# The last output store of an attention kernel, split by rows over two DMA queues

## The edit

`store` gets an argument `rows`. The last of the nine tiles (128 rows x 256 columns, 1 KB a row) is stored by two DMAs: rows 0 to 63 from SP's queue, rows 64 to 127 from ScalarE's. Both wait for the same `out_ready` value. The other eight stores stay on their queues.

```diff
+    LAST = len(OUT_TILES) - 1
...
-        def store(queue, n):
+        def store(queue, n, rows=slice(0, P)):
             j, start, size = OUT_TILES[n]
             at = start % BANK
-            queue.dma_start(out[start // BANK, j * P:(j + 1) * P, at:at + size],
-                            stage[:, j, start:start + size])._wait_ge(out_ready, n + 1).then_inc(out_stored, 16)
+            queue.dma_start(out[start // BANK, j * P + rows.start:j * P + rows.stop, at:at + size],
+                            stage[rows, j, start:start + size])._wait_ge(out_ready, n + 1).then_inc(out_stored, 16)
...
-            for n in range(0, len(OUT_TILES), 2):
+            for n in range(0, LAST, 2):
                 store(sp, n)
+            store(sp, LAST, slice(0, P // 2))
...
-            pool.wait_ge(out_stored, 16 * len(OUT_TILES))
+            pool.wait_ge(out_stored, 16 * (len(OUT_TILES) + 1))
...
-            for n in range(1, len(OUT_TILES), 2):
+            for n in range(1, LAST, 2):
                 store(act, n)
+            store(act, LAST, slice(P // 2, P))
```

## The computation

```python
g_x     = (g_w @ z + g_b).T            # 1024 x 256
theta_x = (theta_w @ x + theta_b).T    # 1024 x 256
phi_x   = phi_w @ z + phi_b            # 256 x 1024
W   = theta_x @ phi_x / 1024
y   = (W @ g_x).T
wy  = w_w @ y + w_b
out = bn_gamma * (wy - bn_mean) * rsqrt(bn_var + 1e-5) + bn_beta + x
```

## Baseline

| | before |
|---|---|
| time, median of 3 runs | 60.01 us (59.6 to 60.52) |
| the profiled execution's own time | 59.18 us |
| its span, first to last instruction, slowest core | 57.6 us (cores 55.7 to 57.6) |
| TensorE busy | 53.7 us (93%) |
| VectorE busy | 38.5 us (67%) |
| ScalarE busy | 29.4 us (51%) |
| granted TensorE clock, both dies | 1.000 |
| output stores, 256 KB, from issue to landing | 2.0 us (SP), 2.1 us (ScalarE) |

### Its profile

How to read it: one execution, slowest core, us unless ns; L and a number is a source line. 1 busy time by engine, 2 the same in 40 slices (tenths; PEclk the granted TensorE clock), 3 DMA queues, 4 the chain that set the end, 5 groups by cost and what they waited for, 6 DMA issues and landing times.

```text
span 57.6 us, 991 instructions; the slowest of 8 cores (55.7 to 57.6 us)
## 1 busy us (share of the span) xinstructions
PE 53.7 (93%) x306; PEld 49.1 (85%) x306; DVE 38.5 (67%) x87; ACT 29.4 (51%) x59; POOL 1.5 (3%) x7
## 2 busy tenths in 40 slices
PE   2978999999999999999999999999999999999930
PEld 2959999999999988899998899888888888888920
DVE  0008866998084599997889999963197575555550
ACT  2805517670641999999249999064499400000000
POOL 3100000000000230000000000000000000000000
PEclk9999999999999999999999999999999999999999
DMA  0289798999999998620000000000000006555555
GB/s 0 53 307 229 211 283 277 304 323 273 316 337 340 333 266 276 252 92 14 0 11 0 6 0 0 0 0 0 0 0 0 0 4 238 215 203 216 201 203 188
DMA packets 4613, 8.60 MB, mean 149 GB/s; under 512 B 640, under 2 KB 1024, under 8 KB 4608
## 3 DMA queue, kind: packets, MB, share of 16 engines
q1 hardware_dynamic: 4032, 7.62, 41.9%
q10 hardware_dynamic: 576, 0.92, 4.3%
HBM read 6.43 MB, written 2.10 MB: 148 GB/s over the span
## 4 chain that ended last, share of the span: by engine, by line
PE 88%; DMA 6%; DVE 1%; issue 0%
PE bank L602 34%; PE bank L658 19%; PE bank L625 10%; PE bank L635 9%; PE bank L629 8%; DMA ZT<-ctxT_dram 6%; PE bank L752 5%; PE bank L609 1%; PE bank L643 1%; DVE ZT L481 1%; PE bank L734 0%; PE bank L649 0%
## 5 line engine op out<-in xcount | busy, mean ns | idle before, releaser
L602 PE MATMUL bank<-Z_high,L_high 128*128 128x512 f32 (+1 forms) x36 | 10.1, 365 | 0.0
L481 DVE SCALAR_TENSOR_TENSOR ZT<-bank,scale,X 128x512 f32<-128x512 f32 (+1 forms) x9 | 6.2, 691 | 3.7 <-PE bank L602 3.7
L625 PE MATMUL bank<-Z_high 128*128 128x260 f32 (+2 forms) x32 | 8.2, 355 | 0.0
L635 PE MATMUL bank<-Z_low,Z_high 128*128 128x256 f32 (+1 forms) x32 | 7.7, 339 | 0.0
L602 PEld LDWEIGHTS bank<-Z_high,L_high 128*128 128x128 f32 x36 | 6.6, 188 | 1.2
L629 PE MATMUL bank<-Z_high,Z_low 128*128 128x260 f32 (+2 forms) x32 | 7.0, 316 | 0.0
L602 PE MATMUL bank<-Z_high,L_low 128*128 128x512 f32 (+1 forms) x18 | 6.6, 365 | 0.0
L658 PE MATMUL bank<-X_high,thetaT_high 128*128 128x512 f32 x16 | 6.4, 402 | 0.0
L383 DVE TENSOR_TENSOR Z_low<-ZT,Z_high 128x512 fp32r<-128x512 f32 x8 | 5.4, 687 | 1.5 <-ACT Z_high L265 1.2
L625 PEld LDWEIGHTS bank<-Z_high 128*128 128x128 f32 x32 | 6.4, 223 | 0.0
L635 PEld LDWEIGHTS bank<-Z_low,Z_high 128*128 128x128 f32 x32 | 6.3, 221 | 0.0
(11 more groups left out here) (87 smaller groups left out, 93.0 us busy)
## 6 DMA issues: line engine op xcount, KB each, us to landing
ZT<-ctxT_dram SPq DMA_DIRECT2D x8, 256.0 KB, 5.8
X<-x_dram SPq DMA_DIRECT2D x8, 256.0 KB, 11.4
out_dram<-ZT SPq DMA_DIRECT2D x4, 256.0 KB, 2.0
out_dram<-ZT ACTq DMA_DIRECT2D x3, 256.0 KB, 2.1
thetaT<-theta_wT_dram SPq DMA_DIRECT2D x1, 512.0 KB, 9.6
phiT<-phi_wT_dram SPq DMA_DIRECT2D x2, 256.0 KB, 10.1
gT<-g_wT_dram SPq DMA_DIRECT2D x1, 512.0 KB, 12.9
wT<-w_wT_dram SPq DMA_DIRECT2D x1, 512.0 KB, 13.8
```

The lines of the kernel that those rows point to most:

```text
L481: nc.vector.scalar_tensor_tensor(out=stage[:, j, start:start + size], in0=bank[OUT_BANK[n]][:, 0:size], scalar=scale[:, j:j + 1], in1=X[:, ...
L602: last = nc.tensor.matmul(dst, stationary(s), moving(m), start=(n == 0 and q == 0), stop=(n == len(blocks) - 1 and q == len(PASSES) - 1))
L625: nc.tensor.matmul(dst, Z_high[:, n, i, 0:P], moving, start=(n == 0 and i not in WHOLE_LAST), stop=False)
L635: mm = nc.tensor.matmul(s_bank(i)[:, 0:s_bank(i).shape[1] - made, 0:P], Z_high[:, n, i, 0:P], Z_low[:, n, lows, :], start=False, stop=(n = ...
```

## Measured

Run time went up by 0.99%.

| | before | after |
|---|---|---|
| time, median of 20 runs each | 59.95 us | 60.46 us |
| ratio after to before | | 1.0099 (95% interval 1.005 to 1.0148) |
| span of the profiled execution, slowest core | 57.6 us | 58.9 us |
| tail: end of VectorE's last finish to the end of the span, median of 8 cores | 1.88 us | 2.39 us |
| the same, lowest and highest core | 1.79 to 2.04 us | 2.29 to 2.56 us |

The kernel is 1.0% slower, some 0.6 us: little, but clear of the noise. The ratio is that of the fast runs alone, the medians take in all 20.

What follows compares the result with a forecast made beforehand. TensorE, then VectorE's last finish, was taken to set the pace until 55.77 us, leaving only the last store's landing for the change to touch. Sum: 60.01 - 0.1 = 59.9 us, range 59.4 to 60.4.

Steps and rivals of the forecast that it cites:

- That TensorE and then VectorE set the pace up to the last store: Before the last store: TensorE's output products until 55.27 us, then VectorE's last finish (0.48 us), ending at 55.77 us.
- What can shrink is the issue (0.33 us for the whole store) and the transfer: Last store's landing, 1.7 us: bytes stay the same; only issue and transfer can shrink, start, queueing and completion are paid anew.
- The term for half a store: Last store: a 64 KB half running alone would save some 0.2 us; both together, 0.1 us.
- The estimate of 0.6 us for the whole store's data: Last store: from the busy slices of the 16 engines, its own data take roughly 0.6 us of its 1.7 us.
- That two queues would run the halves together: Last store: both halves run together, but doubling the queues doesn't double the nearly full engines, so 0.1 us is gained.
- That ScalarE's queue, with a store ahead that lands at 57.1 us, costs nothing: ScalarE's half: the neighbour issued at 55.1 us lands before the end of now, so queueing behind it should cost nothing.
- The way to the slower side that was named: ScalarE's half served only after its neighbour lands at 57.1 us, ending near 58.0 us: 60.5 us; slower by over 2%: 0.02.

## Afterwards

### Why the prediction was wrong

The prediction was 59.9 us, a gain of 0.1 us, with a range of 59.4 to 60.4 us; 60.46 us was measured, just outside it, in the other direction and clear of noise (ratio 1.0099, interval 1.005 to 1.0148). The main cause of the slowdown is the form of the two new stores: each has 64 rows in place of 128. Such a store took 0.53 us to issue where the whole one took 0.33 us, and its first data packet came 1.17 us behind VectorE's last finish in place of 0.85 us. On top of that the second of the two stores begins later than the first, by 0.29 us. The tail, from the end of that finish to the end of the span, grew from 1.88 to 2.39 us (medians of the eight cores).

- That TensorE and then VectorE set the pace up to the last store, so that only its landing counts: right. The output products took 10.96 us and the finish 0.48 us in both kernels, and the slowdown of 0.6 us is the tail's 0.51 us, within the interval (0.3 to 0.9 us).
- "What can shrink is the issue (0.33 us for the whole store) and the transfer", with half a store worth 0.2 us less when alone and 0.1 us when paired: **this is the step that failed**. The term for half a store has the wrong sign. It read the dependence on size from two whole stores of 128 rows, 256 KB landing in 2.1 us and 128 KB in 1.7 us, and carried it to a store with fewer rows. Those two differ in bytes per row and not in rows. On the chip the half was slower than the whole: with only SP's half (rows 0 to 63) stored and the other half left out, the issue took 0.52 us, the landing 2.0 us and the tail 2.08 us, against 0.33, 1.7 and 1.88 us for all 128 rows: the tail 0.20 us longer, where 0.2 us less was expected. The estimate of 0.6 us for the whole store's data was right (0.56 us), and the half's data were somewhat shorter (0.49 us); it is the start that was held to be unchanged, and it came 0.32 us later.
- That two queues would run the halves together, so that the pair costs only 0.1 us more than one half: half right. The second half on ScalarE's queue added 0.31 us to the tail (2.39 for 2.08 us); with both on SP's queue, one behind the other, it added 0.61 us (2.69 us). Split by columns instead, with all 128 rows in each half, the issues went back to 0.33 and 0.37 us and the tail to 2.10 us, and the kernel took 1.0014 times the time before (0.994 to 1.009). So of the 0.51 us, 0.29 us go with the 64 rows and 0.22 us with having two stores at the end, by these medians of eight cores, which scatter by 0.1 us and more. By the last data packet, which scatters less, the 64 rows have the larger part: it ended at 1.41 us behind the finish before, at 1.47 us with the cut by columns and at 1.90 us with the cut by rows.
- That ScalarE's queue, with a store ahead that lands at 57.1 us, costs nothing: right. With that store moved to SP's queue ScalarE's half still landed 2.2 us after its issue, and the tail was 2.42 us. The way to the slower side that was named, this queueing, gave 60.5 us, near the measured time, but by a mechanism that isn't there. Nor did the range, which ended at 60.4 us, take it in.
- That the two stores might disturb each other at their start was not considered. Their issues hardly do: two whole stores issued at the same moment took 0.33 and 0.37 us. Their data do: those of the second store began 0.21 us behind the first's there, 0.18 us with the halves by columns and 0.29 us with the halves by rows.

A slower transfer is to be seen in the traces too, but it isn't what made the tail longer, since half the bytes were through in less time (0.49 for 0.56 us). In the changed kernel, while mostly rows 0 to 63 were stored, the DMA engines moved 191 GB/s at a busy share of 0.84, that is 227 GB/s per full share, where the whole store had 331 GB/s at 0.95, 348 per full share; with SP's half alone it was 191 at 0.81, 236 per full share. The Trainium skill, in "SBUF — State Buffer", section "Door 1: The DMA port swizzle", says that a transfer's bandwidth depends on how many of 16 memory ports its rows reach, and by its table rows 0 to 63 reach 8. The trace agrees in direction for these rows: 236 for 348 GB/s is a factor of 0.68. For rows 64 to 127 it is mixed: in the changed kernel, from ScalarE's queue, a packet of 1 KB took 46 ns on four cores, no more than in the whole store (46 to 48 ns), and 64 to 65 ns on the other four; from SP's queue the same rows took 64 to 66 ns on all eight. No run here separates the ports from other causes.

In "DMA: Bandwidth & Descriptors", section "Issuing engines are not separate DMA queues", the Trainium skill says that starting DMAs on several engines at once saves only the time of starting them. By that no gain was to be had from the transfer, and the column halves agree: their last packet ended at 1.47 us behind the finish, that of the whole store at 1.41 us.

Open: why 64 rows. In one kernel the first pieces of cut stores were issued in 0.36 us (96 rows), 0.53 and 0.55 us (64), 0.34 us (16) and 0.32 us (112, on the two cores where the queue was free again by then), so it isn't the number of rows as such. Of the 0.32 us by which the data begin later, the longer issue covers 0.19 us; where the rest passes is not shown. A last store cut at another row than 64 was not tried.

### What to carry to other kernels

A last store that is already small spends most of its time on issue, start and completion: of the 1.88 us here, 0.56 us were data. Cutting it shortens none of the others and adds a second store that begins later: here 128 KB cut by columns over two queues gained nothing, and cut by rows lost 0.5 us. If a store must be cut, keep all 128 rows in each piece, or measure the row count that is meant; 64 was the bad one here. Don't take the time of half a store from stores that differ in another dimension: look for a row of the same shape, and where there is none, let the range reach to the other side of the time before.

### What was not expected of the hardware

- A store of 64 rows took 522 to 557 ns to issue on either queue, alone or not, where stores of 16, 96 and 128 rows that found their queue free took 332 to 384 ns, and one of 112 rows 322 ns on the two cores where it did.
- Two whole stores issued at the same moment hardly slow each other's issue: 332 and 366 ns for 332 and 338 ns. But the data of ScalarE's began 0.99 to 1.04 us behind the issue, where 0.78 to 0.89 us was usual for a whole store.
- After its 0.53 us issue the data of the 64-row store began only 1.14 to 1.20 us behind the finish, where those of the whole store began at 0.82 to 0.88 us: between 0.9 and 1.2 us the engines' share was 0.01 to 0.05, where it was 0.95 with the whole store.
- Back-to-back 64-row stores on one queue can hold it up: behind a run of cut stores SP's second took 1.3 to 2.4 us to issue, over the eight cores. ScalarE's second in the same kernel, with less ahead of it, took 0.58 to 0.60 us.
